# A two-layer graph attention block with a graph attention head behind it: the normalisation of layer 2 moved wholly to ScalarE, and two orders changed on VectorE

## The diff under test

ScalarE makes all four chunks of layer 2's normalised rows in the steps that have a front graph, between the two parts of elu 0 (the read of its bank before them, the rounded copy after them); VectorE's two chunks stay only in the step without a front graph. On VectorE the third head's first output (`head_out(2, 0)`) goes ahead of the fourth head's weights for chunks 2 and 3 and of elu 1. The peak of layer 1's scores goes ahead of layer 3's weights of chunk 0.

```diff
@@ scalar
                 if s.front:
-                    elu_turned(s, 0)
+                    turned_whole(s, "elu0", 0, ACT.Identity, minus_one[:])
+                if s.front and s.back:
+                    normalise(s.back, 1, norm2, xb[s.back.third], range(NC // 2))
+                if s.back:
+                    normalise(s.back, 1, norm2, xb[s.back.third], range(NC // 2, NC))
+                if s.front:
+                    turned_hi(s, "elu0", 0, h2T, 0)
                     elu_exp(1, SUMS.use(s, "head1", 1)[0])
                 if s.back:
-                    normalise(s.back, 1, norm2, xb[s.back.third], range(NC // 2, NC))
                     for k in range(KC):
                         turned_whole(s, "hn2", k, ACT.Relu, 0.0)
                         turned_hi(s, "hn2", k, norm2.T, k)
@@ vector
                     nc.vector.engine_nop().then_inc(rows_free, 1)
-                    weights3(s, 0)
                 if s.front:
                     peak(s, "1", 0, xl1[:, :, WIDE:WIDE + HEADS], sc1)
                 if s.t == 0:
                     own_edges(s)
                 if s.tail:
+                    weights3(s, 0)
                     weights3(s, 1)
@@ vector
                     head_weights(s, 3, range(0, 2))
-                if s.back:
+                if s.back and not s.front:
 
                     dve.wait_ge(rstd_made[1], s.back.n + 1)
                     for c in range(NC // 2):
@@ vector
                     last.then_inc(hn_made[1], 1)
                 if s.front and s.back:
+                    head_out(2, 0, SUMS.use(s, "head2", 0))
                     head_weights(s, 3, range(2, 4))
                     elu_out(s, s.front, 1)
-                    head_out(2, 0, SUMS.use(s, "head2", 0))
                     head_out(2, 1, SUMS.use(s, "head2", 1))
```

## The computation

```python
def gat_layer(x, mask, W, a_src, a_dst, bias, concat):
    xl = (x @ W).reshape(B, N, H, F)
    asrc = einsum('bnhf,hf->bnh', xl, a_src)
    adst = einsum('bnhf,hf->bnh', xl, a_dst)
    e = leaky_relu(asrc[:, :, None, :] + adst[:, None, :, :], 0.2)
    attn = softmax(where(mask[..., None], e, -1e9), axis=1)
    out = einsum('bsdh,bshf->bdhf', attn, xl)
    ...                                   # concat, or the mean over heads
    return out + bias

# block 1: layers 1 (4 heads of 128) and 2 (1 head of 256)
h = relu(layernorm(x))
h = elu(gat_layer(h, mask, W1, ..., concat=True))
x = x + gat_layer(h, mask, W2, ..., concat=False)
# block 2: layer 3 (1 head of 256), masked by adj
h = relu(layernorm(x))
Wh = h @ W
e = where(adj > 0, leaky_relu(s_i + s_j), -9e15)
x = x + leaky_relu(einsum('bij,bjf->bif', softmax(e, axis=1), Wh))
```

## Where the time went without the edit

| | before |
|---|---|
| median of 3 runs (lowest, highest) | 900.27 us (897.73, 901.47) |
| profiled execution, its own time; span | 903.84 us; 902.1 us |
| granted TensorE clock, mean | 0.985 |
| busy: PE, PEld, DVE, ACT, POOL | 94%, 89%, 74%, 56%, 40% |
| chain that ended last, by engine | PE 81%, DVE 14%, issue 3%, ACT 1% |

### One profiled run, no edit

How to read it: one execution, slowest core, us unless ns; L and a number is a source line. 1 busy time by engine, 2 the same in 40 slices (tenths; PEclk the granted TensorE clock), 3 DMA queues, 4 the chain that set the end, 5 groups by cost and what they waited for, 6 DMA issues and landing times.

```text
span 902.1 us, 17083 instructions
## 1 busy us (share of the span) xinstructions
PE 849.7 (94%) x6367; PEld 804.4 (89%) x6367; DVE 671.4 (74%) x1797; ACT 503.3 (56%) x1138; POOL 361.8 (40%) x375
## 2 busy tenths in 40 slices
PE   8998979999999999999999999999999999999986
PEld 8887979989999998999999999999999999999875
DVE  5747777877878787787887778788777878878633
ACT  3444755566565555656655565665556566563633
POOL 1632424444344444434444443444344344423330
PEclk9999989999999999999999999999999999999998
DMA  6010100111111011111101111100111110000001
GB/s 216 24 48 25 48 24 3 47 48 47 48 48 35 18 44 47 48 48 48 27 21 48 47 48 48 48 25 24 48 48 48 47 48 25 1 2 24 1 24 47
DMA packets 26832, 36.34 MB, mean 40 GB/s; under 512 B 880, under 2 KB 18176, under 8 KB 26752
## 3 DMA queue, kind: packets, MB, share of 16 engines
q1 hardware_dynamic: 26752, 35.27, 11.9%
HBM read 26.88 MB, written 8.39 MB: 39 GB/s over the span
## 4 chain that ended last, share of the span: by engine, by line
PE 81%; DVE 14%; issue 3%; ACT 1%; DMA 1%; POOL 0%; SPq 0%; DVEq 0%; ACTq 0%
PE sums L1105 39%; PE proj L1071 17%; PE sums L1144 11%; DVE prob L879 4%; PE rows L1088 4%; PE turn L1057 3%; PE turn L1122 3%; DVE halves L715 2%; DVE rel L766 2%; PE rows L1080 1%; DVE prob L824 1%; DVE prob L779 1%; PE sums L1159 1%; DVE top L741 1%; DVE stats L727 1%
## 5 line engine op out<-in xcount | busy, mean ns | idle before, releaser
L1105 PE MATMUL sums<-y,prob 128*128 128x129 f32 x2048 | 248.9, 279 | 19.5 <-issue 19.0
L1105 PEld LDWEIGHTS sums<-y,prob 128*128 128x128 f32 x2048 | 241.2, 195 | 24.6 <-issue 22.8
L779 DVE SCALAR_TENSOR_TENSOR prob<-rows,r,mask 128x512 f32<-128x512 f32 x320 | 221.2, 742 | 28.4 <-PE rows L1088 28.4
L1071 PE MATMUL proj<-w,hT 128*128 128x264 f32 (+2 forms) x1152 | 157.5, 292 | 1.7 <-POOL hT L375 1.1
L375 POOL TENSOR_TENSOR hT<-whole,hT 128x512 fp32r<-128x512 f32 x62 | 78.0, 1280 | 179.9 <-ACT hT L451 179.9
L1071 PEld LDWEIGHTS proj<-w,hT 128*128 128x128 f32 x1152 | 146.6, 192 | 3.5 <-POOL hT L375 1.3
L436 ACT COPY xl<-proj 128x258 f32<-128x258 f32 (+2 forms) x256 | 95.7, 374 | 82.1 <-PE proj L1071 78.9
L375 POOL TENSOR_TENSOR h2T<-whole,h2T 128x512 fp32r<-128x512 f32 x64 | 82.4, 1287 | 98.8 <-ACT h2T L451 98.8
L1105 PE MATMUL sums<-xl,prob 128*128 128x257 f32 x512 | 114.0, 379 | 0.0
L1144 PE MATMUL sums<-xl,prob 128*128 128x256 f32 x480 | 110.3, 378 | 0.0
L1105 PEld LDWEIGHTS sums<-xl,prob 128*128 128x128 f32 x512 | 95.6, 189 | 13.7 <-DVE prob L779 0.3
(11 more groups left out here) (106 smaller groups left out, 1114.6 us busy)
## 6 DMA issues: line engine op xcount, KB each, us to landing
adj_in<-in_adj SPq DMA_DIRECT2D x16, 1024.0 KB, 5.0
x_in<-in_x SPq DMA_DIRECT2D x16, 512.0 KB, 3.8
out_x<-o SPq DMA_DIRECT2D x15, 512.0 KB, 3.0
prob<-in_L_gnn_W SPq DMA_DIRECT2D x1, 512.0 KB, 4.6
xl<-in_L_gnn_W SPq DMA_DIRECT2D x1, 512.0 KB, 7.3
out_x<-prob SPq DMA_DIRECT2D x2, 256.0 KB, 2.2
xl<-in_L_gnn_W SPq DMA_DIRECT2D x1, 256.0 KB, 7.5
bias<-in_L_gnn_b SPq DMA_DIRECT2D x1, 256.0 KB, 7.4
```

What stands on the lines that cost most here:

```text
L779: nc.vector.scalar_tensor_tensor(out=into[:, c, :], in0=rows_b[k][:], scalar=sc.r[:, c, i:i + 1], in1=mask[b.slot][:, c, :], op0=ALU.max, ...
L1071: last = nc.tensor.matmul(proj_b[b][:, 0:n], parts[a][:, k, c * P:(c + 1) * P], w[v][k], start=(k == 0 and a == 0 and v == 0), stop=(k == ...
L1105: last = nc.tensor.matmul(sums_b[k][:, j * n:(j + 1) * n], weight[:, c, d * P:(d + 1) * P], y(c), start=(c == 0), stop=(c == NC - 1))
```

## Timing with the edit

Change in run time: -3.0%.

| | before | after |
|---|---|---|
| median of the runs, us (lowest to highest) | 900.87 (897.73 to 905.05) | 875.25 (874.09 to 875.75) |
| ratio, 95% interval | | 0.970 [0.966, 0.974] |
| span of the profiled execution | 902.1 | 874.0 |
| mean granted TensorE clock | 0.985 | 0.985 |

A forecast was written before the change was run, and what follows sets the result against it. The prediction took TensorE to bound the kernel: two breaks removed, 15 x 1.21 + 14 x 0.54 = 25.7 us, against 4.5 us of new waits, a gain of about 21 us, giving 879 us, range 873 to 888.

The forecast's parts named there:

- The bank: Before the fourth head's first output: TensorE's 1.21 us wait for a PSUM bank goes, the bank being read about 2.9 us earlier.
- The peak: Layer 1's peak on VectorE: comes about 1 us earlier, more than TensorE's 0.54 us wait before the peak transposes.
- VectorE's 1.69 us of normalisation: VectorE's share of layer 2's normalisation, listed with two masked weights and an elu as ahead of the bank's reading.
- The size of what was removed: TensorE's two breaks: 1.21 us in 15 steps and 0.54 us in 14, together 25.7 us.
- The new waits: TensorE at the elus of head 2 and the fourth head: 0.2 to 0.4 us per step, together 4.5 us.
- The first place: Head 2's elu: its exponential some 0.15 us later, TensorE 1.2 us earlier, so a new wait.
- The second place: The fourth head's elu, behind the mask: a new TensorE wait expected there too.
- The rival that did not come: ScalarE's longer string before the transposes slips over 2 us behind TensorE each step: about 907 us; chance of slower 0.03.
- the four chunks: ScalarE's normalised chunks of layer 2: still end near 463.8, ahead of TensorE's transposes at 464.21.

## Review

### Why the prediction was right, and which terms it mis-sized

**The main cause.** The gain of 25.6 us comes from two changed orders on VectorE, which took one break out of TensorE's list in 15 steps and a second in 14 of them; the step went from 52.79 to 51.06 us. The larger break, read as 1.21 us, was TensorE waiting before the fourth head for the PSUM bank that holds the third head's first output. With that output's reading moved ahead of the last two weights and of the elu, and the peak moved as well, but with the normalisation left half on VectorE, the kernel took 875.7 us, the same as with everything (875.3 us). The peak alone brought it from 901.6 to 893.7 us.

**The bank, right.** The prediction took the wait labelled "issue" for a wait on this bank, from the code, and had the bank left about 2.9 us earlier, near 463.5, and the last weight ready near 465.0, when TensorE would come at 465.25. In the kernel before, VectorE read the output behind the elu:

```profile
464.95 0.68 DVE L806 SCALAR_TENSOR_TENSOR elu<-ez,z 128x512 f32<-128x512 f32 x1
465.74 0.61 DVE L795 SCALAR_TENSOR_TENSOR z<-sums,rz,bias 128x128 f32<-128x128 f32 x2
```

The reading ended at 466.35 and TensorE started at 466.45, while the last weight had been ready since 465.02. After the change (whose step runs 11.9 us earlier on the trace) the reading ended at 451.54 and the last weight at 452.86, which is 463.4 and 464.8 on the times of before, and the fourth head started with no wait.

**The peak, right.** It was to come about 1 us earlier, more than the wait before its transposes. From the start of the second layer's first projection VectorE began the peak 2.02 us later before the change (430.97 and 428.95) and 1.15 us later after it (469.77 and 468.62), and the break was gone.

**What the move to ScalarE was for, not told apart.** The prediction listed VectorE's 1.69 us of normalisation among what stood ahead of the bank's reading, and counted the change as one. The parts are far from equal. Moving the chunks alone made the kernel slower, 911.2 us against 901.6: VectorE then waited 1.46 us for an exponential that ScalarE made behind the chunks, and TensorE's wait grew to 1.69 us. Under the new order the move was worth 0.04 us a step. The two chunks could stay on VectorE because the bank's reading behind them still ended 0.67 us ahead of TensorE; only the last weight came 0.13 us late. The 1.69 us was no size of the work either: in the one step without a front graph, with only small operations of 128x4 on GpSimd beside them, the same two chunks took 0.74 us, and in the 15 others the second of them began just after a subtraction of GpSimd had begun and ended 0.15 us or so after it. The traces put some 0.95 us of it down to that hold, which no run tested by itself. The hold did not go away with the chunks: behind the move the elu of head 1 ran into the same subtraction and took 1.24 us instead of 0.68.

**The size of what was removed, too small.** The sum priced the two breaks at 1.21 + 0.54 = 1.75 us by the idle time in TensorE's rows, 25.7 us in all. The step says otherwise: it became 1.73 us shorter although two new waits of 0.23 and 0.26 us stood in it (each measured by taking it away alone; that they add up is assumed), so about 1.73 + 0.49 = 2.22 us were removed. From start to start it is seen directly: from the second layer's first projection to the peak's transposes it was 2.23 us (428.95 to 431.18) and is 1.53 (468.62 to 470.15), 0.70 us less for an idle time of 0.54; from the turn of the normalised rows to the fourth head it was 2.24 us (464.21 to 466.45) and is 0.87 (503.37 to 504.24), 1.37 less for an idle time of 1.21. Behind each break the next stretch took another 0.05 and 0.07 us more than without one (0.41 instead of 0.36, 1.86 instead of 1.79), 2.19 us together. The idle column counts from a matmul's end as the profile gives it, and where no break follows, the next group starts 0.16 us or so ahead of that end; both rows hide just that. By the Trainium skill ("Perfetto Trace Analysis", section "Tensor Engine Instruction (MATMUL, LD_WEIGHTS)") the profiler computes a matmul's end from its size and does not observe it; the two pairs of distances above agree with that. The peak's price of 0.54 us seemed exact when the peak alone was moved and the step went down by 0.53 us, but there about 0.75 us went and the first 0.22 us of a new wait came.

**The new waits, too small, and one in another place.** The prediction put 0.2 to 0.4 us a step, 4.5 us together, on TensorE coming too early for the elu of head 2 and for that of the fourth head. Measured were 0.23 + 0.26 = 0.49 us a step, if they add up some 7 us. The first place was right and its reason wrong. The prediction had ScalarE's exponential set that elu; with a second exponential put ahead of it the elu started 0.61 us later and ended at the same moment, and the step grew by 0.04 us only. The elu was held by GpSimd: it ended 0.55 us after GpSimd's subtraction both before and after the change, and with the second of GpSimd's two subtractions there cut to a quarter it took 0.69 us instead of 1.32 and the step went to 50.83 us. The second place was wrong. The fourth head's elu cost nothing (TensorE turned it 3.14 us after the projections ahead of it had begun, at 511.99 and 508.85; before the change it was 3.15 us, at 474.04 and 470.89). The wait appeared instead where the peak's vanished break had brought TensorE nearer to a copy on ScalarE that stands behind an exponential of 0.6 us; with the copy ahead, the step went to 50.80 us.

**The rival that did not come.** The prediction's way to a slower kernel was that ScalarE's longer string would slip behind TensorE. It did not: the four chunks ended at 451.79, 0.52 us ahead of their turn at 452.31 (463.7 on the times of before, where 463.8 was forecast). With the move alone the kernel was slower, but by a wait of VectorE for ScalarE, and by the elu behind it that GpSimd held, and not by late rows.

**Why the total still fell in the range.** The two sizes err in opposite ways, by about 0.47 us a step for what went and 0.19 for what came, and leave 0.28 us a step, 4 us in all: 879 forecast, 875 measured. That they offset each other was luck; the place and the cause of the main break were not.

### What to carry to other kernels

When an engine waits for a bank, look first at what its reader does between having the result and reading it: moving one short reading ahead of longer work that nobody awaits yet gave here what 1.69 us taken from the same engine didn't. Before counting an operation's time as work, compare it with the same operation at a place where nothing on the neighbour engine can hold it: of these 1.69 us only some 0.74 was work, by the traces. Price a break in TensorE's list from start to start against a stretch without a break, not by the idle column, and look for new waits on the weight loads, where they show first. Before moving an engine's work to another, check what will stand behind it there: the same move was worth nothing under one order and cost 0.9% under the other.

### What the runs showed of the hardware that was not expected

**VectorE held by GpSimd.** A VectorE operation with two SBUF inputs was held while GpSimd's subtraction ran. The elu (128x512, `ez` and `z` in SBUF) took 0.68 to 0.69 us alone and 1.24 to 1.37 us when it started 0.69 to 0.82 us before the end of a subtraction, and then ended 0.54 to 0.56 us after that end, in all eight kernels. Begun 0.32 us before the end it took 0.88 us (the kernel with the move to ScalarE alone), begun 0.16 us before it 0.71 us. The masked weights (`rows` in PSUM, the mask in SBUF) and the head outputs (`sums` in PSUM) took their usual 0.68 to 0.74 and 0.30 us each while GpSimd ran. By the Trainium skill ("SBUF — State Buffer", section "Who interferes with whom") a VectorE instruction with two SBUF inputs contends with a GpSimd instruction that reads SBUF, one with at most one SBUF input outside the two-port modes doesn't, and the one that comes second is blocked and not slowed. By that rule the elu's end would follow GpSimd's whatever its own start, and the traces agree: 0.55 us between the two ends where the elu started 0.16, 0.32, 0.70, 0.77 or 0.81 us before GpSimd was done, and 0.69 us for the elu with GpSimd done ahead of it.

**GpSimd held by VectorE.** The same happens the other way round. GpSimd's addition for the output (`o<-o,xb`, 128x512) took 1.27 us, but 1.56 to 1.66 us in the 14 steps of the kernel before in which one of VectorE's weights of layer 3 (`prob<-maskT,empty,prob`, two SBUF inputs) was already running (in the same step from 442.09 for 0.73 us, GpSimd from 442.30); the weight kept its 0.73 us. In these rows it is the one that started second that took longer.

**The normalised chunks.** They read one tile of SBUF, and were held too. Of the 32 in the kernel before, in ns, shortest, median and longest:

```profile
L945 DVE TENSOR_SCALAR hn<-xb,stats,rstd x32: 401/411/1371, 92.1 to 869.1; 128x256 f32<-128x256 f32 x32
```

The long one is the second of a pair in each of the 15 steps, begun 0.08 us after GpSimd's subtraction for elu 0 (462.25 to 463.55 in the step from 423.4 to 476.2) and ended 0.15 us after it (463.70). A mean over the group, 0.84 us here, shows a slower operation where there is a wait. No experiment moved that subtraction, so this rests on the traces alone.
